# Block 1's score matrix: columns left of the diagonal taken by transposing kept copies instead of by matmul

## What was changed

Units still write all 1024 columns of their scores. Unit u now multiplies only columns from 128u on; ScalarE copies the part right of the diagonal block to SBUF (`upper`, after the mask was made, before the maximum overwrites the bank), and later units fill their columns left of the diagonal by transposing the kept blocks. The tables of side steps are changed with it.

```diff
--- before.py
+++ after.py
@@ -29,7 +29,7 @@
 
 
 
-AUX1 = {1: ([], ["pw0"]), 2: ([], ["ot0"]), 3: ([], ["pw1"]), 4: (["h0T0"], ["h0T1"]), 5: (["hT0"], ["hT1"]),
+AUX1 = {1: (["pw0"], []), 3: (["ot0"], ["pw1"]), 4: (["h0T0"], ["h0T1"]), 5: (["hT0"], ["hT1"]),
         6: (["hrow0"], ["norm"]), 7: (["ot1"], ["hrow1"])}
 LN_AT = (0, 1)
 SCALE_AT = 2
@@ -39,17 +39,17 @@
 
 AUX1_PRE = {
     0: ([], ["ln1_stats0", "ln1_stats1", "ln1_norm"]), 1: (["pw0", "ln1_relu0"], ["ln1_relu1"]), 2: ([], ["h1t0"]),
-    3: (["ot0"], ["pw1", "h1t1"]), 4: (["h0T0"], ["h0T1"]), 5: (["hT0"], ["hT1"]), 6: (["g0"], ["norm"]),
-    7: (["ot1"], ["hrow0", "hrow1"]),
+    3: (["ot0"], ["pw1", "h1t1"]), 4: (["h0T0"], ["h0T1"]), 5: (["hT0"], ["hT1"]), 6: (["g0"], ["norm", "hrow0"]),
+    7: (["ot1"], ["hrow1"]),
 }
 AUX1_LAST = {
-    0: (["pw0"], []), 1: (["g1", "pw1"], ["gsplit", "norm"]), 2: (["ot0"], []), 3: (["last", "gmid"], ["nd"]),
-    4: (["ag0a", "ag0b"], ["ag0c", "ag0"]), 5: (["lng_stats0"], ["ag1a", "ag1b", "ag1c"]),
-    6: (["ag1"], ["lng_stats1", "ot1"]), 7: (["lng_apply0"], ["lng_apply1"]),
+    0: (["pw0"], ["pw1"]), 1: (["g1", "gsplit"], ["norm"]), 2: (["ot0"], []), 3: (["gmid", "last"], ["nd"]),
+    4: (["ag0a", "ag0b", "ag0c"], ["ag0"]), 5: (["ag1a"], ["lng_stats0"]),
+    6: (["ag1b", "ag1c", "ag1"], ["lng_stats1", "ot1"]), 7: (["lng_apply0"], ["lng_apply1"]),
 }
-TAIL1 = ["E7", "H6", "L6", "T6", "lng_relu", "c2", "c3", "T7", "O0", "L7", "fo0", "x1t0", "x1t1", "q0", "off", "H7",
-         "q1", "k0", "k1", "d0", "d1", "d2", "d3", "O1", "v0", "fo1", "v1"]
-SEAM_BANK = {"x1t0": 0, "x1t1": 3, "k0": 2, "k1": 3, "q0": 0, "q1": 7, "v0": 1, "v1": 3}
+TAIL1 = ["L6", "E7", "lng_relu", "T6", "c2", "c3", "T7", "H6", "O0", "x1t0", "x1t1", "H7", "q0", "q1", "k0", "k1",
+         "off", "d0", "L7", "fo0", "d1", "d2", "d3", "O1", "v0", "fo1", "v1"]
+SEAM_BANK = {"x1t0": 1, "x1t1": 7, "k0": 2, "k1": 0, "q0": 0, "q1": 7, "v0": 1, "v1": 3}
 PREP1 = ["h0T0", "h0T1", "hT0", "hT1", "hrow0", "hrow1"]
 
 
@@ -530,6 +530,7 @@
         hrow = sb("hrow", [P, 2, T, D], F32)
         z = sb("z", [P, 2, N], BF16)
         prob = sb("prob", [P, 2, N], F32)
+        upper = sb("upper", [P, P * T * (T - 1) // 2], F32)
         top = sb("top1", [P, T], F32)
         nmax = sb("nmax", [P, T], F32)
         den = sb("den", [P, 2, T], F32)
@@ -574,6 +575,7 @@
         aux_ready = sem("aux_ready")
         aux_free = sem("aux_free")
         s_ready = sem("s_ready")
+        upper_kept = sem("upper_kept")
         z_done = sem("z_done")
         zfar_done = sem("zfar_done")
         top_done = sem("top_done")
@@ -598,6 +600,7 @@
         scores = [banks[:, 2 * k:2 * k + 2, :].rearrange("p a n -> p (a n)") for k in range(2)]
 
         PER = 11
+        right_of = [P * (i * (T - 1) - i * (i - 1) // 2) for i in range(T)]
         PW = 2
         SYM_POOL = 3
         VSTEPS = 5 * PW + 1
@@ -855,6 +858,12 @@
                 nc.scalar.activation(prob[:, u % 2, :], scores[u % 2], ACT.Exp, bias=nmax[:, u:u + 1],
                                      accum_out=den[:, par, u:u + 1]).then_inc(exp_done, 1)
 
+            def keep_upper(U, u):
+
+                act.wait_ge(z_done, U + 1)
+                nc.scalar.activation(upper[:, right_of[u]:right_of[u] + P * (T - 1 - u)], scores[u % 2][:, P * (u + 1):N],
+                                     ACT.Copy).then_inc(upper_kept, 1)
+
             def evac_hi(ub, u):
                 U = ub * T + u
                 act.wait_ge(thi_ready, U + 1)
@@ -888,6 +897,8 @@
                 for u in range(T):
                     if bk != 0 or u >= 1:
                         exp_unit(U0 + u - 1, (u - 1) % T, par if u >= 1 else 1 - par)
+                    if u < T - 1:
+                        keep_upper(U0 + u, u)
                     for s in pieces[u][0]:
                         aside(s)
                     if bk != 0 or u >= 2:
@@ -967,6 +978,8 @@
             def max_unit(U, u):
 
                 hold(zfar_done, U + 1)
+                if u < T - 1:
+                    dve.wait_ge(upper_kept, U // T * (T - 1) + u + 1)
                 nc.vector.tensor_tensor_reduce(scores[u % 2], scores[u % 2], z[:, u % 2, :], 1.0, -3.0e38, ALU.add, ALU.max,
                                                top[:, u:u + 1]).then_inc(top_done, 1)
                 if not isinstance(U, int) or U >= T:
@@ -1157,9 +1170,15 @@
                 else:
 
                     pe.wait_ge(adjT_copied, 2 * U + 2)
-                for k in range(2):
-                    ins = nc.tensor.matmul(scores[u % 2][:, HALF * k:HALF * (k + 1)], hT[:, par, P * u:P * (u + 1)],
-                                           hT[:, par, HALF * k:HALF * (k + 1)], start=True, stop=True)
+                if u > 0:
+                    pe.wait_ge(upper_kept, U // T * (T - 1) + u)
+                for i in range(u):
+                    c = right_of[i] + P * (u - i - 1)
+                    nc.tensor.transpose(scores[u % 2][:, P * i:P * (i + 1)], upper[:, c:c + P], ident[:, :])
+                for lo, hi in ((P * u, HALF), (max(HALF, P * u), N)):
+                    if lo < hi:
+                        ins = nc.tensor.matmul(scores[u % 2][:, lo:hi], hT[:, par, P * u:P * (u + 1)], hT[:, par, lo:hi],
+                                               start=True, stop=True)
                 ins.then_inc(s_ready, 1)
 
             def transpose_unit(U, u):
@@ -1230,7 +1249,7 @@
                 for u in range(T):
                     if u == 0:
 
-                        pe.wait_ge(aux_free, base(bt) - (2 if bk == 0 else 3))
+                        pe.wait_ge(aux_free, 4 if bt == 0 else base(bt - 1) + lists(0 if bt == 1 else bt - 1 if bt - 1 >= B - 2 else None)[1].index("hT1") + 1)
                     scores_unit(U0 + u, u, par)
                     aside(0, u)
                     if bk != 0 or u >= 2:
```

## The program it belongs to

```python
h = jnp.einsum('bnc,cd->bnd', inputs, W) + b_lin
scores = jnp.einsum('bnd,bmd->bnm', h, h) * graph[None, :, :]
scores = jnp.where(scores == 0.0, NEG, scores)
attention = jax.nn.softmax(scores, axis=2)
return jnp.einsum('bnm,bmd->bnd', attention, h) + b
```

## Where the time went without the edit

| | before |
|---|---|
| median of 3 runs | 1204.25 us (1203.71 to 1204.42) |
| the profiled execution's own time | 1205.89 us |
| its span | 1204.1 us |
| PE busy | 1127.3 us (94%) |
| DVE (VectorE) busy | 813.0 us (68%) |
| ACT (ScalarE) busy | 791.2 us (66%) |
| POOL (GpSimd) busy | 535.9 us (45%) |

### One profiled run, no edit

One profiled execution on the slowest core, in us unless ns is written; L12 is line 12 of the kernel. 1 busy time (PEld: TensorE's weight loads), 2 busy tenths in 40 slices (PEclk: granted clock), 3 DMA queues, 4 the chain that ended last, 5 costly groups with the idle time before them and its releaser, 6 DMA issues.

```text
span 1204.1 us, 25642 instructions
## 1 busy us (share of the span) xinstructions
PE 1127.3 (94%) x10166; PEld 748.6 (62%) x10166; DVE 813.0 (68%) x1701; ACT 791.2 (66%) x1444; POOL 535.9 (45%) x835
## 2 busy tenths in 40 slices
PE   4699999999999889999999999999999999999996
PEld 3355565665566466576667668657657666766554
DVE  4876786676666557665785676675676578567686
ACT  4345545554632377877795796886787779578774
POOL 2433333343333034156437626555555643763451
PEclk9799999999999999999999999999999999999999
DMA  7001011011000300200400210130030040021010
GB/s 217 2 19 36 2 36 35 1 36 53 1 19 19 79 1 13 68 2 1 115 2 1 68 48 2 36 80 2 24 92 2 1 114 2 1 62 54 1 37 18
DMA packets 64214, 42.27 MB, mean 35 GB/s; under 512 B 2272, under 2 KB 61024, under 8 KB 64096
## 3 DMA queue, kind: packets, MB, share of 16 engines
q1 hardware_dynamic: 64096, 40.64, 12.4%
HBM read 21.76 MB, written 12.58 MB: 29 GB/s over the span
## 4 chain that ended last, share of the span: by engine, by line
PE 50%; ACT 9%; DVE 3%; POOL 1%; issue 1%; DMA 0%; DVEq 0%; SPq 0%
PE banks L1985 15%; PE banks L2001 9%; PE banks L1974 9%; PE banks L466 6%; ACT prob L1645 4%; PE banks L458 2%; PE banks L494 2%; PE banks L1957 2%; ACT pt L1655 1%; PE banks L451 1%; DVE prob L1795 1%; PE banks L1949 1%; PE banks L1941 1%; ACT pt L1666 1%; ACT L1639 1%
## 5 line engine op out<-in xcount | busy, mean ns | idle before, releaser
L1795 DVE CUSTOM_DVE_ANT_0 prob<-banks,off 128x1024 f32<-128x1024 f32 x256 | 306.5, 1219 | 106.2 <-PE banks L1974 105.7
L1645 ACT ACTIVATE prob<-prob,ntop 128x1024 f32<-128x1024 f32 x256 | 295.4, 1154 | 13.5 <-DVE ntop L1795 12.5
L1985 PEld LDWEIGHTS banks<-ident,prob 128*128 128x128 f32 x2048 | 226.3, 142 | 112.6 <-issue 61.3
L1985 PE MATMUL banks<-ident,prob 128*128 128x128 f32 x2048 | 274.4, 277 | 12.9 <-ACT pt L1655 10.9
L1655 ACT ACTIVATE pt<-banks 128x512 f32<-128x512 f32 x158 | 94.3, 597 | 91.4 <-PE banks L1985 90.8
L1974 PE MATMUL banks<-qk 32*128 32x512 f32 x512 | 145.6, 645 | 5.1 <-DVE ntop L1795 3.3
L780 POOL TENSOR_SCALAR z<-z 128x1024 bf16<-128x1024 bf16 x64 | 67.1, 1048 | 163.8 <-DVE z L964 163.4
L1161 PE MATMUL banks<-hT 128*128 128x512 f32 x256 | 125.7, 615 | 5.4 <-ACT prob L855 3.9
L855 ACT ACTIVATE prob<-banks,nmax 128x1024 f32<-128x1024 f32 x64 | 71.2, 1112 | 85.8 <-DVE nmax L976 85.7
L1974 PE MATMUL banks<-kswap,qswap 32*128 32x512 f32 x448 | 126.2, 640 | 0.0
L1184 PE MATMUL banks<-pt,hrow 128*128 128x512 f32 x256 | 121.4, 600 | 0.0
(11 more groups left out here) (204 smaller groups left out, 1762.4 us busy)
## 6 DMA issues: line engine op xcount, KB each, us to landing
xin<-in_x SPq DMA_DIRECT2D x8, 512.0 KB, 5.5
pt<-in_adj SPq DMA_DIRECT2D x8, 512.0 KB, 10.3
h1x<-after_block SPq DMA_DIRECT2D x8, 512.0 KB, 4.5
x_of_two_batches<-h1x SPq DMA_DIRECT2D x8, 512.0 KB, 3.2
after_block<-xn SPq DMA_DIRECT2D x7, 512.0 KB, 3.5
qswap<-qk SPq DMA_DIRECT2D x14, 256.0 KB, 3.8
hid<-x_of_two_batches SPq DMA_DIRECT2D x7, 512.0 KB, 5.2
hid<-after_block SPq DMA_DIRECT2D x7, 512.0 KB, 4.0
```

The source lines that it names most:

```text
L1645: nc.scalar.activation(prob[:, u % SLOTS, :], prob[:, u % SLOTS, :], ACT.Exp, bias=ntop[:, u:u + 1], scale=-1.0, accum_out=den[:, par, u:u ...
L1795: nc.vector.tensor_tensor_reduce(prob[:, u % SLOTS, :], scores[u % 2], off[:, u // H, :], 1.0, 3.0e38, ALU.add, ALU.min, ntop[:, u:u + 1]) ...
L1985: ins = nc.tensor.transpose(banks[:, BANK_T + half, P * q:P * (q + 1)], prob[:, u % SLOTS, P * t:P * (t + 1)], ident[:, :])
```

## A guess before measuring

The prediction took TensorE to bound block 1's steady batches. It summed 10 us from five steady batches, nothing from the first and 4 us from the last two and the seam: 1204 - 14 = 1190 us, range 1181 to 1200.

## Timing with the edit

Run time went down by 1.6%.

The changed kernel takes 1185.32 us (median of 4 runs, 1184.36 to 1185.65) against 1204.34 us for the kernel before on the same chip: a ratio of 0.984, with a 95% interval of 0.9823 to 0.9857, 19.0 us less.

A forecast was written before the change was run, and what follows sets the result against it.

The forecast's parts named there:

- TensorE is the limit of a steady batch: Block 1's steady batches: TensorE sets the time, busy for all 45 us from 70 to 115 us at full granted clock.
- The allowance for narrow products: Steady batches: products of 128 or 256 columns cost more by the column, each loading its weights; 0.7 us a batch allowed.
- The 0.225 us a block: Scores of a unit on TensorE: price read for multiplying a 128-column block, against 0.110 us for a transpose.
- The wait fits by a few tenths: Scores needing the previous unit's mask and copy: a 640-column copy ends by 215.3, TensorE has work until about 215.7.
- charged 0.5 us a batch: Wait for mask and copy: 0.5 us a batch lost where side steps on VectorE or ScalarE come first.
- The prediction said 4.5: ScalarE: seven new copies add some 4.5 us a batch, from 0.60 us for 512 columns; ScalarE has the room.
- gave the first batch nothing: First batch of block 1: no gain, as TensorE is busy only 31.9 of 43 us.
- The last two batches and the seam: End of block 1: TensorE idles in part and side steps move; 2 us each given, 4 us gained.
- 10 us for five steady batches: Steady batches of block 1: 2 us gained in each of five, 10 us.
- the rival: Chain of scores, mask, copy, scores stalls TensorE; some 28 us lost against 20 saved, ending at 1212 us; slower: 0.09.

## Afterwards

### Why the prediction was right on the cause and too cautious in its terms

**What sets the end.** The prediction held that TensorE is the limit of a steady batch (the second to the sixth of eight), so that work taken from it comes off the time. That was right. In the kernel before, TensorE was busy all of a steady batch of 42.45 us; after, it is busy all of 39.58 us. The main cause of the measured 19.0 us is this: 28 of 64 score blocks a batch are transposed instead of multiplied, a transpose holds TensorE for 0.110 us and a product of the same 128 columns for 0.215 (1.72 us for eight), and 28 x 0.105 = 2.94 us. The measured steady batch is 2.87 us shorter, and five of them make 14.4 us. Over all eight batches 2.94 us each would be 23.5, and TensorE's busy time fell by 23.5 us, from 1127.3 to 1103.8. A kernel with the new tables, copies and waits but all blocks multiplied took 1205.93 us; putting the transposes in place of the products alone brought it to 1185.32.

The Trainium skill's page "FP8 and Floating Point Precision", in "TensorE Precision Notes", says that true float32 takes four passes through the array. An estimate from that at 2.4 GHz (the granted clock of the steady batches is 1.00), 4 x 128 / 2.4 = 213 ns a block, agrees with the trace's 215.

**The allowance for narrow products failed.** The prediction took 0.7 us a batch off for pieces of 128 and 256 columns, "as each still loads its weights". The trace after shows none of it: a 128-column piece held TensorE 0.22 us, the same by the column as a full unit of 1024 columns at 1.72 us. The record of one of its weight loads is 0.19 us long, but two of them took 0.30 us together, so they start 0.11 us apart, and the two fit beside the 0.22 us. The 0.225 us a block that the prediction started from was read from a unit behind products of the power iteration, whose scores took 1.80 us; the units around it took 1.72. It was 0.01 too high, which took 0.3 of the 0.7 back.

The Trainium skill's page "TensorE: Matmul & The Clock Gate", in "LDWEIGHTS (loading the stationary operand)", gives a weight load as its columns over 1.2, in ns, from which an estimate for 128 columns is 107. The trace's 0.11 us from one load to the next agrees; its record of 0.19 does not.

**The wait fits by a few tenths: right, and nothing was lost.** The prediction saw that a unit's scores now need the mask and the copy of the unit before, found them a few tenths ahead, and charged 0.5 us a batch for places where side steps come first. It worked the margin out for a copy of 640 columns, 0.4 us, and the changed kernel has 0.42 there. The tightest place is another, the copy of 896 columns in a batch's first unit: it ends 0.22 us before TensorE takes it up. In the steady batches TensorE waits for no copy. With each copy doubled a steady batch grew by 1.87 us and the kernel to 1199.11 us, and TensorE then started 0.15 us after a late copy's end: so the margins are real, and the thinnest is some 0.07 us. The copies' records add up to 4.2 us a batch on ScalarE. The prediction said 4.5, but its own row of 0.60 us for 512 columns gives 4.2 for the 3584 columns of a batch. They cost nothing in the steady time.

**What kept the 0.5 at zero was the steady table, which the prediction did not price.** The tables place the side steps among the units; the new steady one moves the output step and a step of the power iteration. With the new tables alone and all products left in, the kernel took 1201.82 us against 1203.80 for the kernel before in the same session, and a steady batch gained nothing (42.40 us). Yet the new scores with the old tables took 1192.94 us, 7.6 more than the changed kernel; in the traces it is 1.4 us in each steady batch and 2.0 in the last two. In the steady batches TensorE waited there 5.8 us, up to 1.4 at a time, for ScalarE's layer-norm step, and never for a kept block. The output step on VectorE stood ahead of unit 3's mask, the mask came 1.58 us after its scores, the new copy waits for the mask, and ScalarE does the layer-norm step behind that copy. With the output step alone put back, the kernel took 1187.89 us and a steady batch 0.93 us more; with the power step alone put back, 0.2 us more. So the charge was near a third of what the old table costs, and too large with the new one: with this term and the one for narrow products the prediction took some 0.9 us a batch too little, 2 us where 2.87 were measured.

**The first batch and the last two.** The prediction gave the first batch nothing because TensorE idles there, and it gave 0.5 us, but not for that reason. The stretch that was read, 27 to 70 us, begins 14 us before the first exponential; from that to the next batch's, TensorE was busy 35.7 of 38.4 us in the kernel before, and the transposes did bring 2.4 us. The tables brought 1.1 more, and the copies and waits took 3.0, as the kernel with all products left in shows. That the sum is near nothing is luck. The last two batches and the seam (from the last exponential to block 2's first scores) were given 4 us and brought 5.4: 2.4 from the tables, 4.0 from the transposes, less 0.7 for copies and waits and 0.2 in the seam.

**The sum.** 10 us for five steady batches was 14.4, 4 us for the end of the block was 5.4, and the rival (over 0.5 us lost at each of 56 copies) did not come about: 1185.32 us against 1190, inside the range of 1181 to 1200.

### What to carry to other kernels

Where TensorE is busy all of a stretch, a 128-column block of a symmetric float32 product took half as long transposed from a kept copy as multiplied (0.110 against 0.215 us); take both prices from the starts of following instructions, not from the lengths of their records. A new copy on an engine that has room cost nothing here as long as it ended before the busy engine needed it; doubled, it cost 1.87 us a batch. It also ties that engine's later steps to whatever the copy waits for; look in that engine's program order for a long step behind it that the busy engine needs. Then move side steps so that what releases the copy comes first: the two moves here were worth 0.05 us a batch with all blocks multiplied and 1.4 us with the transposes.

### What the runs showed of the hardware that was not expected

Record lengths mislead as prices on TensorE. A 128x128 float32 transpose has a record of 273 ns and its weight load one of 140, and yet a row of them advances by 110 ns each. The Trainium skill's page "TensorE: Matmul & The Clock Gate", in "Part 4: PE-mode transpose", names some 275 ns for a bfloat16 transpose in a kernel, most of it access latency. The records of 273 ns agree with that length; the starts 110 ns apart show that the records of following transposes overlap. ScalarE's copies from PSUM grow evenly with their width, from 277 ns for 128 columns to 917 for 896, or 0.83 ns a column above a fixed 170; and where TensorE waited for one of them, it started 0.15 us after the copy's end.
